# Mixing stage: two pairs of lookahead, gathered rows added and their moments taken in the heads' phase, own buffers for the softplus

**Profile.** The page is one execution under the profiler, slowest core; times in us unless marked ns, Lnnn a source line. Parts: engine busy times, 40 slices in busy tenths (PEclk is TensorE's granted clock), DMA queues, the critical chain, the costliest instruction groups (busy, mean ns, idle before and its releaser), DMA issues. The chain is left out here.

```text
span 1875.3 us, 37697 instructions
## 1 busy us (share of the span) xinstructions
PE 1617.8 (86%) x11654; PEld 1414.2 (75%) x11654; DVE 1322.8 (71%) x3538; ACT 875.7 (47%) x2316; POOL 478.3 (26%) x620
## 2 busy tenths in 40 slices
PE   6989379999956999999999999899974389996998
PEld 4768279999956777777787786777853378886998
DVE  6847746666637887887877878878754657774787
ACT  3435345444425484574764855846722433321111
POOL 2423233433322021010120210110001255552343
PEclk9979579999987999999999999999985589998999
DMA  3337332324121112011021120120104033322222
GB/s 120 114 97 257 115 124 88 104 84 133 48 56 38 29 33 56 18 41 43 27 47 28 36 53 23 36 51 21 30 27 152 24 99 110 113 91 57 61 79 58
DMA packets 122973, 132.45 MB, mean 71 GB/s; under 512 B 56484, under 2 KB 103680, under 8 KB 121660
## 3 DMA queue, kind: packets, MB, share of 16 engines
q1 hardware_dynamic: 92578, 71.26, 13.4%
q0 software_dynamic: 23168, 51.22, 9.5%
q10 hardware_dynamic: 7108, 8.70, 1.4%
HBM read 81.75 MB, written 40.18 MB: 65 GB/s over the span
## 5 line engine op out<-in xcount | busy, mean ns | idle before, releaser
L1963 DVE SCALAR_TENSOR_TENSOR mx_xs<-mx_padded,mx_taps,mx_xs 128x228 f32<-128x228 f32 x594 | 232.6, 450 | 17.7 <-ACT mx_xs L1811 9.8
L1450 PE MATMUL x_ps_up<-x_rowsT_hi,x_up_hi 128*128 128x256 f32 (+1 forms) x668 | 194.8, 292 | 11.5 <-issue 5.8
L1450 PE MATMUL x_ps_up<-x_rowsT_lo,x_up_hi 128*128 128x256 f32 (+1 forms) x668 | 190.2, 285 | 0.0
L1450 PE MATMUL x_ps_up<-x_rowsT_hi,x_up_lo 128*128 128x256 f32 (+1 forms) x668 | 189.5, 284 | 0.0
L2153 PE MATMUL mx_ps_out<-w_out,mx_zs 128*114 128x256 f32 x704 | 174.5, 391 | 3.8 <-DVE mx_zs L2037 3.8
L2144 PE MATMUL mx_ps_fm<-mx_att_block,mx_vals 114*64 114x114 f32 x1408 | 165.4, 390 | 7.4 <-ACT mx_att_block L1792 4.1
L1736 POOL TENSOR_TENSOR mx_mark<-mx_mark 1x1 f32<-1x1 f32 x11 | 4.9, 445 | 642.2 <-DVE mx_index L1860 563.1
L1838 ACT ACTIVATE mx_y<-mx_zs 128x456 f32<-128x456 f32 x88 | 50.2, 581 | 239.3 <-DVE mx_zs L2037 239.3
L2153 PEld LDWEIGHTS mx_ps_out<-w_out,mx_zs 128*114 128x114 f32 x704 | 118.1, 177 | 56.2 <-issue 28.0
L1461 PE MATMUL x_ps_down<-x_down_hi,x_inner_hi 128*128 128x256 f32 (+1 forms) x518 | 153.0, 295 | 4.5 <-DVE x_inner_lo L1404 2.5
L1363 ACT ACTIVATE x_act_out<-x_ps_up,x_up_bias 128x256 f32<-128x256 f32 x184 | 87.9, 478 | 144.3 <-PE x_ps_up L1450 144.3
(11 more groups left out here) (350 smaller groups left out, 4827.3 us busy)
## 6 DMA issues: line engine op xcount, KB each, us to landing
expert_rows<-x_result SPq DMA_DIRECT2D x48, 256.0 KB, 2.4
expert_rows<-at_zeros SPq DMA_DIRECT2D x9, 1024.0 KB, 7.8
mx_att_block<-mx_att SPq DMA_DIRECT2D x198, 45.1 KB
tk_patches<-in_patches SPq DMA_DIRECT2D x22, 342.0 KB
x_up_raw<-in_w_in POOLq DMA_DIRECT2D x7, 1024.0 KB
x_down_raw<-in_w_out POOLq DMA_DIRECT2D x7, 1024.0 KB
lam_rows<-mx_level_parts SPq DMA_DIRECT2D x22, 228.0 KB
at_raw<-in_in_proj SPq DMA_DIRECT2D x9, 512.0 KB, 5.8
```

Source lines behind the costliest of these rows:

```text
L1450: ins = pe.matmul(out, wt[p][:, u, k, m * 128:m * 128 + w], xt[:, k, :], start=(k == 0 and c == 0), stop=(k == KE - 1 and c == 2))
L1963: v.scalar_tensor_tensor(dst, padded[:, n % RING, :, c:c + SEQ], taps[:, n, c:c + 1], dst, ALU.mult, ALU.add).then_inc(conv_step if c < TA ...
```

**Timings so far.**

- time, median of 3 runs: 1874.64 us (1873.72 to 1878.31)
- the profiled execution: 1877.1 us, span 1875.3 us
- mean granted TensorE clock: 0.914 of full speed
- PE busy, whole span: 1617.8 us (86%)
- DVE busy, whole span: 1322.8 us (71%)
- ACT busy, whole span: 875.7 us (47%)
- stretch 656 to 1254 us (eight turns of the mixing): PE 557.66, DVE 484.50, ACT 375.24 us busy of 598
- granted clock there: 0.97

**Reference program.**

```python
h = h + _L0_ffn_ref(_layernorm(h, axis=-1), ...)     # two of eight experts per token, weighted by their shares
h = h + _L1_attn_ref(_layernorm(h, axis=-1), ...)    # the mixing
...
zxbcdtdl = hidden_states @ in_proj_w.T + in_proj_b
z, xBC, dt, dl = ...
xBC = silu(sum(pad(xBC)[:, i:i + T, :] * conv_w[:, i] for i in range(4)))
x, Bm, Cm = ...
dt = softplus(dt + dt_bias);  v = x * dt[..., None]
lam = softplus(L[None, None] * dl)
decay = exp(where(causal, gc[:, :, :, None] - gc[:, :, None, :], -inf))   # gc: running sum of -exp(A_log) * dt
att = einsum('btgn,bsgn->bgts', Cm, Bm) * decay * take_along_axis(lam, level)
y = einsum('bhts,bshp->bthp', att, v) + x * D
yz = y * silu(z)
return (yz * rsqrt(mean(yz * yz) + EPS) * norm_w) @ out_proj_w.T + out_proj_b
```

**Change tried.**

`ahead` gets a second slot, so that the stream rows of pair i + 2 are loaded, and its expert rows gathered, in turn i. The additions (`front_shares`) and moments of pair i + 2 stand in turn i at the last group of heads (first tile) and behind the groups (second tile), with `add_squares` of the last group behind the second tile's additions. The inverse root of pair i + 1 is interleaved with convolution tiles 0 to 3, and its normalization stands behind tiles 8 and 9. `dtl` and `grown` get buffers of their own. The loops of VectorE and SyncE have four iterations of two turns, with three turns written behind; before the loop VectorE adds the rows of pair 1. GpSimd loads the level rows first and gathers afterwards, once the transposes of the pair before are done.

```diff
-        ahead = sb("ahead", [R, 2, E])
+        ahead = sb("ahead", [R, 2, 2, E])
-        dtl, grown = (gathered[:, b]... for b in range(2))
+        dtl = sb("dtl", [R, 2, DTL])
+        grown = sb("grown", [R, 2, DTL])
         # SyncE
-            with sp.Fori(0, PAIRS - 1) as i:
-                turn(i, False)
-            turn(PAIRS - 1, True)
+            with sp.Fori(0, (PAIRS - 3) // 2) as k:
+                for p in range(2):
+                    turn(2 * k + p, p)
+            turn(PAIRS - 3, 0)
+            turn(PAIRS - 2, 1, more=False)
+            turn(PAIRS - 1, 0, more=False, last=True)
         # GpSimd, turn
-                pool.wait_ge(ahead_ready, 2 * i + 2)
-                if not last:
-                    pool.wait_ge(index_ready, i + 2)
                 pool.wait_ge(lam_stored, 32 * i + 32)
                 pool.wait_ge(out_read, i + 1)
-                pool.wait_ge(marked, i + 1)
-                pool.tensor_tensor(mark[:, 1:2], ...)
-                if not last:
-                    front_gather(i + 1)
+                marker(2 * i + 2)
                 ...
+                if more:
+                    pool.wait_ge(index_ready, i + 3)
+                    pool.wait_ge(turned_ready, i + 2)
+                    marker(2 * i + 3)
+                    front_gather(i + 2)
         # VectorE, turn
-            SHARES_AFTER = 8
+            NORMED_AFTER = 8
...
                 root = iter(())
+                if not last:
+                    v.wait_ge(moments_ready, 2 * i + 4)
+                    root = front_root(i + 1)
                 for n in range(0, CONV_TILES, 2):
                     ...
-                    if n in (SHARES_AFTER - 2, SHARES_AFTER) and not last:
-                        front_shares(i + 1, [int(n == SHARES_AFTER)])
-                    if n == SHARES_AFTER and not last:
-                        v.wait_ge(moments_ready, 2 * i + 4)
-                        root = front_root(i + 1)
-                    if n == SHARES_AFTER + 6 and not last:
+                    if n == NORMED_AFTER and not last:
                         assert next(root, True)
-                        front_normed(i + 1)
+                        front_normed(i + 1, 1 - p)
...
+                    if more and g == GROUPS - 1:
+                        front_shares(i + 2, k + 1, p, 0)
+                        front_moments(i + 2, p, 0)
+                if more:
+                    front_shares(i + 2, k + 1, p, 1)
                 add_squares(i, GROUPS - 1)
+                if more:
+                    front_moments(i + 2, p, 1)
...
             dtl_totals(0)
-            with v.Fori(0, PAIRS - 1) as i:
-                step.enter(i, per_turn)
-                turn(i, False)
-                step.leave(PAIRS - 1, per_turn)
-            turn(PAIRS - 1, True)
+            for h in range(2):
+                front_shares(1, 0, 1, h)
+                front_moments(1, 1, h)
+            with v.Fori(0, (PAIRS - 3) // 2) as k:
+                step.enter(k, 2 * per_turn)
+                for p in range(2):
+                    turn(2 * k + p, k, p)
+                step.leave((PAIRS - 3) // 2, 2 * per_turn)
+            turn(PAIRS - 3, (PAIRS - 3) // 2, 0)
+            turn(PAIRS - 2, 0, 1, more=False)
+            turn(PAIRS - 1, 0, 0, more=False, last=True)
```

More of the change, by code:

```diff
@@ L1573, in mix_sequences @@
         logd, miss = (decay[:, b].rearrange("p (t c) -> p t c", t=2) for b in range(2))
-        dtl, grown = (gathered[:, b].rearrange("p c e -> p (c e)").rearrange("p (t c) -> p t c", t=2) for b in range(2))
+        dtl = sb("dtl", [R, 2, DTL])
+        grown = sb("grown", [R, 2, DTL])
         small = sb("small", [R, 3, 2])
@@ L1606, in mix_sequences @@
         gather_done = [[sem(f"gather_done{h}{c}") for c in range(2)] for h in range(2)]
-        stream_in = sem("stream_in")
+        stream_in = [sem(f"stream_in{p}") for p in range(2)]
         ahead_ready = sem("ahead_ready")
@@ L1674, in _, with front_load @@
         def _(sp):
-            def front_load(i):
-                sp.dma_start(ahead[:, :, :], stream.rearrange("(i t) r e -> i r t e", t=2)[i]).then_inc(stream_in, 16)
+            def front_load(i, p):
+                sp.dma_start(ahead[:, p, :, :], stream.rearrange("(i t) r e -> i r t e", t=2)[i]).then_inc(stream_in[p], 16)
             def store_levels(i):
@@ L1692, in spread, with turn @@
                     sp.dma_start(att_block[rows, g % 2, b], att[rows, g]).then_inc(block_ready[g % 2], 16)
-            def turn(i, last):
-                if not last:
+            def turn(i, p, more=True, last=False):
+                if more:
                     sp.wait_ge(residual_ready, i + 1)
-                    front_load(i + 1)
+                    front_load(i + 2, p)
                 for g in range(2, GROUPS):
@@ L1704, in turn @@
                 sp.dma_start(stream.rearrange("(i t) r e -> i r t e", t=2)[i], result[:, :, :]).then_inc(result_stored, 16)
-            front_load(0)
+            front_load(0, 0)
+            front_load(1, 1)
             for dst, src in const_loads:
@@ L1724, in front_gather, with marker, turn @@
                                                 bass.IndirectOffsetOnAxis(ap=index[:, h, c:c + 1], axis=0)).then_inc(gather_done[h][c], 16)
-            def turn(i, last):
-                pool.wait_ge(ahead_ready, 2 * i + 2)
-                if not last:
-                    pool.wait_ge(index_ready, i + 2)
+            def marker(n):
+                pool.wait_ge(marked, n)
+                pool.tensor_tensor(mark[:, 1:2], mark[:, 0:1], mark[:, 0:1], ALU.add).then_inc(marked, 1)
+            def turn(i, more):
                 pool.wait_ge(lam_stored, 32 * i + 32)
                 pool.wait_ge(out_read, i + 1)
-                pool.wait_ge(marked, i + 1)
-                pool.tensor_tensor(mark[:, 1:2], mark[:, 0:1], mark[:, 0:1], ALU.add).then_inc(marked, 1)
-                if not last:
-                    front_gather(i + 1)
+                marker(2 * i + 2)
                 for h in range(2):
@@ L1751, in _ @@
             pool.memset(mark[:, :], 0.0).then_inc(marked, 1)
-            pool.wait_ge(marked, 1)
             pool.memset(factor[:, 0:HEADS], 1.0).then_inc(ones_ready, 1)
@@ L1760, in _ @@
             pool.tensor_tensor(first_bias[:, :], fm_bias[:, 0:CONV_TILES], taps[:, :, TAPS - 1], ALU.mult).then_inc(first_bias_ready, 1)
+            pool.wait_ge(index_ready, 2)
+            pool.wait_ge(turned_ready, 1)
+            marker(1)
+            front_gather(1)
             pool.wait_ge(zero_filled, 2)
@@ L1763, in _ @@
                 pool.dma_start(total_of[LROWS + p * SPT:LROWS + (p + 1) * SPT], io["block_of"].rearrange("(b t) (c s) -> b t c s", b=SPT, c=SPT)[:, 0]).then_inc(own_cast, 16)
-            with pool.Fori(0, PAIRS - 1) as i:
-                turn(i, False)
-            turn(PAIRS - 1, True)
+            with pool.Fori(0, PAIRS - 2) as i:
+                turn(i, True)
+            turn(PAIRS - 2, False)
+            pool.sem_inc(marked, 1)
+            turn(PAIRS - 1, False)
         @block.scalar
@@ L1860, in front, with front_shares @@
                 v.tensor_copy(index[:, :, :], slots[:, :, bass.ds(2 * i, 2)].rearrange("p c h -> p h c")).then_inc(index_ready, 1)
[L1862 to L1872, removed]
+            def front_shares(i, k, p, h):
+                v.wait_ge(stream_in[p], 16 * k + 16)
+                v.wait_ge(gather_done[h][0], 16 * i + 16)
+                step(v.scalar_tensor_tensor(ahead[:, p, h, :], gathered[:, h, 0, :], shares[:, 0, bass.ds(2 * i + h, 1)],
+                                            ahead[:, p, h, :], ALU.mult, ALU.add))
+                v.wait_ge(gather_done[h][1], 16 * i + 16)
+                v.scalar_tensor_tensor(ahead[:, p, h, :], gathered[:, h, 1, :], shares[:, 1, bass.ds(2 * i + h, 1)],
+                                       ahead[:, p, h, :], ALU.mult, ALU.add).then_inc(ahead_ready, 1)
@@ L1874, in front_root, with front_moments, front_normed @@
+            def front_moments(i, p, h):
+                v.wait_ge(ahead_ready, 2 * i + h + 1)
+                moments(v, step, ahead[:, p, h, :], stats[:, h], mv[:, h, :]).then_inc(moments_ready, 1)
             def front_root(i):
                 return inverse_root(v, root_step, ROOT_STEPS * i, rstd[:, :], sumsq[:, :], std[:, :], mv[:, :, 1])
-            def front_normed(i):
+            def front_normed(i, p):
                 v.wait_ge(root_step, ROOT_STEPS * (i + 1))
                 for h in range(2):
-                    normalize(v, normed[:, h, :], ahead[:, h, :], mv[:, h, :], rstd[:, h:h + 1]).then_inc(normed_ready, 1)
+                    normalize(v, normed[:, h, :], ahead[:, p, h, :], mv[:, h, :], rstd[:, h:h + 1]).then_inc(normed_ready, 1)
@@ L1943, in add_squares, with turn @@
                 v.tensor_tensor(squares_sum[:, :, :], y[:, k % 2], before, ALU.add).then_inc(squares_added, 1)
-            SHARES_AFTER = 8
-            def turn(i, last):
```

(28 more changed lines are left out.)

**Predicted.** TensorE, ScalarE and VectorE were taken as coupled through four PSUM banks and four convolution tiles. Minus 12 and 7, plus 2, 4.5 and 3.5 us gave minus 9 us, from 1874.6 to 1865.5 us, range 1856 to 1874 us.

**After the run.** Faster: a run takes 1.3% less time than it did.

The changed kernel takes 1848.61 us (median of 4 runs, 1844.99 to 1856.50) against 1874.18 us for the kernel before, measured beside it. The ratio is 0.9866 (95% interval 0.983 to 0.9903), 25.6 us less. The profiled execution took 1845.0 us, its span is 1843.3 us.

What follows compares the result with a forecast made beforehand.

Steps and rivals of the forecast that it cites:

- the wait that the moved work causes amid the convolution: Projection phase: ScalarE's second wait per turn, behind the additions and moments, should vanish; ten turns times 1.2 us, minus 12 us.
- the wait that a return to the loop's head causes: Start of the turn: six of ten boundaries lose VectorE's 2.2 us loop return and ScalarE's first wait, minus 7 us.
- The charge at the turn's end: Heads: the second tile's additions delay the last sum of squares, plus 0.5 us in nine turns, 4.5 us.
- The charge before the loop: Before the loop: the additions of pair 1 stand bare on VectorE, plus 3.5 us.
- the transfers keep wide margins: Transfers: the gather has most of a turn to land; no time was charged.
- The charge for the root: First convolution tiles: the root's steps lengthen the first wait by 0.4 us at four turn boundaries, plus 2 us.

**Why the prediction was wrong.**

It forecast faster, and by 9 us (1865.5 us, at the least 1856 us); the kernel gained 25.6 us. Right were the direction, the wait that the moved work causes amid the convolution, and the wait that a return to the loop's head causes. Wrong were the charges set against the gain: 4.5 us at the turn's end did not come, 3.5 us before the loop did not show, and 2 us for the inverse root came at about half. Both gains were taken too small besides, and a third, 1.9 us in turn 0, was not seen.

**The main cause.** The additions and moments of the next pair kept VectorE from the convolution for 1.9 us per tile, and ScalarE and TensorE, coupled to it by four buffers, each stood still for 1.2 to 1.3 us per turn. Moving this work to the end of the heads took that wait away in ten turns. The prediction had it at 12 us, and this term held, a little too small: with the work put back amid the convolution the kernel took 1867.5 us instead of 1848.6 us. By the traces its mixing is 18.7 us longer; 5.2 us of that came from longer pauses at the loop's head, and 13.5 us from the placement. Turns without a return of the loop are 71.4 us with the move and 72.7 us without it. The root's steps and the normalization went back as well in that run; moving these two alone made the turns about 0.2 us shorter, so they are not what made it slower.

**The two turns per iteration.** Six of nine returns to the head of VectorE's loop are gone, each a pause of 2.1 to 2.4 us; the prediction counted six of ten, though the way from the loop's last turn into the code behind it never had a pause. It took 1.2 us for each (7 us), the mean of TensorE's waits for both reasons. But the wait at the turn's start is the longer of the two, on ScalarE 1.47 to 1.58 us against 1.25 us in the turns of the kernel before. With VectorE's loop alone unrolled the kernel took 1865.1 us, 9.6 us less, and a turn 1.7 us less.

**The charge at the turn's end, the step that failed most.** The late sum of squares was to cost 0.5 us in nine turns, 4.5 us. It does come 0.31 us later, but the final reduce follows the last gating by 4.33 us in both kernels. What the reduce waits for is TensorE, which multiplies by the sum only behind its last projection: in the kernel after the sum ends at 864.19 us and TensorE comes to it at 864.47 us. With the moved work left out altogether the kernel took 1847.2 us in its one run, within the scatter of the changed kernel's runs (1845.0 to 1856.5 us), turns 1 to 9 together were 0.2 us shorter, and the reduce again came at 4.33 us. VectorE's idle time there, 1.56 + 0.65 + 1.56 us, holds the 3.4 us of work. The margin is thin: 0.28 us more of delay, and TensorE would have had to wait for the sum.

**The charge before the loop.** The additions for pair 1 were to stand bare on VectorE: plus 3.5 us. VectorE does reach turn 0 3.3 us later, counted from the first gather. But ScalarE paced the start, itself waiting for TensorE, in the kernel after:

```profile
578.42 0.46 ACT L1823 ACTIVATE mx_padded<-mx_ps_fm,mx_fm_bias 128x228 f32<-128x228 f32 x1 [2.62 <-PE mx_ps_fm L2140]
...
579.70 0.45 ACT L1823 ACTIVATE mx_padded<-mx_ps_fm,mx_fm_bias 128x228 f32<-128x228 f32 x1 [0.40 <-PE mx_ps_fm L2140]
...
584.24 0.40 ACT L1813 ACTIVATE mx_xs<-mx_xs 128x228 f32<-128x228 f32 x1
```

The first convolved tile (584.24) is there when ScalarE gets to it, 37.7 us behind the first gather; in the kernel before it was 37.6 us. No run took these additions alone away from there. The start took 36.6 to 38.1 us in the three kernels without them and 37.7 to 38.9 us in the three with them, so some tenths of a us cannot be excluded, 3.5 us can. Start and turn 0 together became 3.4 us shorter instead of longer. The prediction had also written that the transfers keep wide margins. That was true of the new kernel and missed that the old one had no margin in turn 0: VectorE waited 0.56 and 1.39 us there for the gather of pair 1.

**The charge for the root.** The root's steps among the first tiles were to lengthen the first wait by 0.4 us in four turns, 2 us. With the root and the normalization alone moved back most turns were 0.1 to 0.4 us shorter, and the mixing 0.8 us: the charge was real and about half as large. In turns with a return the first wait became shorter nonetheless (0.96 to 1.21 us against 1.47 to 1.58 us), because a second idle time on VectorE, 0.5 to 0.8 us among the first taps, has gone. In the turn of the kernel before that starts at 880 us it was this:

```profile
886.58 5.59 DVE L1963 SCALAR_TENSOR_TENSOR mx_xs<-mx_padded,mx_taps,mx_xs 128x228 f32<-128x228 f32 x15 [0.68 <-DVE mx_xs L1963]
```

**The sum.** In the traces the mixing lost 26.9 us. Turns 1 to 9 gave 23.4 us: 10.0 when VectorE's loop alone was unrolled, and 13.3 more with the rest of the change. Turn 0 with the start gave 3.4 us: counted from ScalarE's first convolved tile, turn 0 took 69.0 us before, 67.1 us with the earlier gather but the additions amid the convolution, and 65.6 us after, so 1.9 us came by the earlier gather and 1.5 by the placement. The last turn gave 0.15 us. What stays open is why the second idle time of 0.5 to 0.8 us went, and why another order of the same instructions makes it 1.8 to 2.3 us at the same place; neither was tried by itself.

**What to carry to other kernels.**

Where several engines are coupled by a short ring of buffers, work for later that sits on one in-order engine stops the others once it exceeds the ring's slack (here 3.4 us of work cost 1.3 us in each turn), and costs little in a phase in which that engine waits for another (here under 0.2 us per turn): look for the idle times ahead of its instructions and fill them up to their length. Before charging a delayed instruction, see whether its consumer waited for it or for something else issued ahead of it; work of one engine ahead of a loop costs little when another paces the start (here 3.3 us of delay on VectorE, of which ScalarE showed 0.1 us). Two turns per loop iteration are worth trying wherever the trace shows "issue" idle time at the head of a turn.

**What the runs showed of the hardware.**

A return to the head of VectorE's loop cost 2.1 to 2.4 us of idle time on it, in every kernel here, while the fall from the loop's last turn into the code behind cost nothing (the residual follows the reduce by 1.63 us there, and by 3.8 to 4.1 us with a return). The queue that carries instructions moved less once six returns were gone. Its row of the page of the kernel before (packets, MB, share of 16 engines):

```profile
q14 instruction: 83, 0.68, 0.1%
```

The same row of the kernel after:

```profile
q14 instruction: 62, 0.51, 0.1%
```

The traces also tie this queue to the pauses in time. In each of the 24 returns of the six kernels a packet of 8 KB starts on it 0.2 to 0.5 us after the pause begins, and the pause ends 1.4 to 1.6 us after that packet has landed. At the 36 ends of a turn without a return no packet starts in the 5 us before the next turn. So the pause goes with a load of code. That the load is what VectorE waits for is an inference, since the trace does not say which engine a packet is for.

The Trainium skill, "Advanced Engine Details and Errata", section "ISA Cache", says that an engine other than TensorE holds two lines of 256 instructions. By that rule a body longer than the two lines has to be loaded anew at each return. The two turns of the changed kernel's loop have 573 recorded instructions on VectorE, and the load at each of their three returns agrees with it. The one turn of the loop before has 289, which the two lines could hold, and its trace shows a load at each of the nine returns all the same; there the measurement decides. The same page of the Trainium skill, section "Control Flow Timing", gives a compare-and-branch about 108 ns, so by that page the branch alone is a small part of the 2.2 us measured.

A second idle time can follow among the first taps. It was 0.5 to 0.8 us after every return of the kernel before and of the one with VectorE's loop alone unrolled, 1.8 to 2.3 us in the three turns after a return when the additions stood amid the convolution of the changed kernel, and absent with them in the heads' phase. Each of these 15 idle times too ends 1.4 to 1.7 us after a further packet of that queue has landed. The changed kernel has such a packet as well (it lands at 726.56 us, with VectorE back from its pause at 725.31), but VectorE works through it. What the order of the code changes may be how many instructions the first load brings; that was not tried.
